# Key projections two batches ahead before the values in two cross attentions

### What is the reference?

```python
q = _split_heads(query @ Wq.T + bq, B)
k = _split_heads(key @ Wk.T + bk, B)
v = _split_heads(value @ Wv.T + bv, B)
scores = jnp.einsum('bhqd,bhkd->bhqk', q, k) / math.sqrt(HEAD_DIM)
scores = jnp.where(mask[:, None, :, :] == 0, NEG_INF, scores)   # first cross attention only
attn = jax.nn.softmax(scores, axis=-1)
out = jnp.einsum('bhqk,bhkd->bhqd', attn, v)
```

### What does the change do?

In both cross attentions the keys of batch `s + 2` take the place of its values inside batch `s`, and the values come last, on PE, ACT and DVE alike; SyncE issues the key copies ahead of the next context load and the next maximum rows. The keys and values of the layer's third batch move out of batch `s0` into the stretch ahead of it. POOL splits the third context before it makes the first `q2b`, and ACT before its first `q1b`. The copies into `q1` wait for the upper half of the queries alone. In x1, the work on the bias (`oH`, `oL`, `bo`) comes earlier, in banks 4 and 2. The number of matmuls, evictions and DMAs is the same.

```diff
@@ sync
                     def queries(j, *which):
                         n = PAIRS * int(x[1]) + j
-                        sp.wait_ge(sem("x_qL"), n + 1)
                         for to, i, half in (("q1", 0, 0), ("q1", 1, 0), ("q2", 0, 1)):
                             if to not in which:
                                 continue
+                            sp.wait_ge(sem("x_qL" if half else "x_qH"), n + 1)
...
+                    contexts(s0 + 2)
                     queries(0, "q1", "q2")
-                    contexts(s0 + 2)
                     keys(s0 + 1)
...
                     queries(1, "q1")
+                    keys(s0 + 2)
                     for s in range(s0, s0 + B):
...
                         max_rows(s, 1)
+                        if t and t + 2 < B:
+                            keys(s + 2)
                         if t + 3 < B:
                             contexts(s + 3)
                         if t + 1 < B:
                             max_rows(s + 1, 0)
-                        if t + 2 < B:
-                            keys(s + 2)
@@ gpsimd
                     lower_queries(0)
-                    g.wait_ge(sem("quarter"), 1)
-                    block_queries(s0)
                     if l == "x0":
                         penalty(1)
                     split_context(s0 + 2)
+                    g.wait_ge(sem("quarter"), 1)
+                    block_queries(s0)
                     lower_queries(1)
@@ scalar
                     for m in range(KH):
                         upper_keys(s0 + 1, m, 6 - m)
-                    block_queries(s0)
                     context_values(s0 + 1, 0, 4)
                     context_values(s0 + 1, 2, 3)
                     split_context(s0 + 2)
...
+                    block_queries(s0)
                     queries(1, 7)
+                    for m in range(KH):
+                        upper_keys(s0 + 2, m, 6 - m)
+                    context_values(s0 + 2, 0, 4)
+                    max_rows(s0, 0)
+                    context_values(s0 + 2, 2, 3)
                     block_queries(s0 + 1)
-                    context_values(s0 + 2, 0, 6)
-                    max_rows(s0, 0)
-                    context_values(s0 + 2, 2, 5)
...
                         exponentials(s, 1)
                         if t and t + 2 < B:
-                            context_values(s + 2, 0, 7)
+                            upper_keys(s + 2, 0, 7)
                         exponentials(s, 2)
                         if t and t + 2 < B:
-                            context_values(s + 2, 2, 7)
+                            upper_keys(s + 2, 1, 7)
                         exponentials(s, 3)
                         if t + 1 < B:
                             max_rows(s + 1, 0)
                         exponentials(s, 4)
-                        if t + 2 < B:
-                            upper_keys(s + 2, 0, 7)
+                        if t and t + 2 < B:
+                            context_values(s + 2, 0, 7)
                         exponentials(s, 5)
-                        if t + 2 < B:
-                            upper_keys(s + 2, 1, 7)
+                        if t and t + 2 < B:
+                            context_values(s + 2, 2, 7)
@@ vector
-                    maxima(s0, range(XH))
+                    maxima(s0, range(0, 4))
+                    lower_keys(s0 + 2, 0, 6)
+                    maxima(s0, range(4, 6))
+                    lower_keys(s0 + 2, 1, 5)
+                    maxima(s0, range(6, XH))
...
-                        maxima(s + 1, range(0, 5))
+                        maxima(s + 1, range(0, 4))
                         if l == "x1" and even is not None and even:
                             normalize(l, even - 1, lambda b: res[:, b])
+                        if t and t + 2 < B:
+                            lower_keys(s + 2, 0, 7)
+                        maxima(s + 1, [4])
                         if t:
                             outputs(s - 1)
+                        maxima(s + 1, range(5, 7))
+                        if t and t + 2 < B:
+                            lower_keys(s + 2, 1, 7)
                         if l == "x0" and even is not None:
                             residual(even)
-                        maxima(s + 1, range(5, 11))
+                        maxima(s + 1, range(7, 12))
                         if l == "x0" and even is not None:
                             normalize(l, even, lambda b: res[:, b])
-                        maxima(s + 1, [11])
-                        if t + 2 < B:
-                            lower_keys(s + 2, 0, 7)
                         maxima(s + 1, range(12, XH))
-                        if t + 2 < B:
-                            lower_keys(s + 2, 1, 7)
@@ tensor
-                    maxima(s0, 0, 1, 2, 3)
-                    values(s0 + 2, 0, 6)
+                    maxima(s0, 0, 1)
+                    keys(s0 + 2, 0, 6)
+                    maxima(s0, 2, 3)
+                    keys(s0 + 2, 1, 5)
                     maxima(s0, 4, 5)
-                    values(s0 + 2, 1, 6)
-                    maxima(s0, 6, 7, 8)
+                    values(s0 + 2, 0, 4)
+                    maxima(s0, 6, 7)
+                    values(s0 + 2, 1, 4)
+                    maxima(s0, 8, 9)
                     max_rows(s0, 0)
-                    maxima(s0, 9, 10, 11)
-                    values(s0 + 2, 2, 5)
-                    maxima(s0, 12, 13, 14, 15)
+                    values(s0 + 2, 2, 3)
+                    maxima(s0, *range(10, XH))
...
                         if t and t + 2 < B:
-                            values(s + 2, 0, 7)
+                            keys(s + 2, 0, 7)
                         maxima(s + 1, 4)
-                        if t and t + 2 < B:
-                            values(s + 2, 1, 7)
                         if t:
                             outputs(s - 1)

                         unit(2, 5, 6)
                         maxima(s + 1, 7)
                         if t and t + 2 < B:
-                            values(s + 2, 2, 7)
+                            keys(s + 2, 1, 7)
...
                         unit(4, 10, 11)
-                        if t + 2 < B:
-                            keys(s + 2, 0, 7)
+                        if t and t + 2 < B:
+                            values(s + 2, 0, 7)
                         maxima(s + 1, 12)
+                        if t and t + 2 < B:
+                            values(s + 2, 1, 7)
                         attend(s, 0)

                         unit(5, 13, 14)
                         maxima(s + 1, 15)
-                        if t + 2 < B:
-                            keys(s + 2, 1, 7)
+                        if t and t + 2 < B:
+                            values(s + 2, 2, 7)
```

More of the change, by code:

```diff
@@ L774, in split_outputs @@
                         nc.scalar.activation(xa["oH"][:].rearrange("p b t q -> p (b t q)"), PB[:, 3, 0:400], ACT.Copy).then_inc(sem("x1_oH"), 1)
+                    if l == "x1":
+                        act.wait_ge(sem("x1_oTp"), 1)
+                        nc.scalar.activation(xa["oH"][:, 0], PB[:, 4, 0:ST].rearrange("p (t q) -> p t q", t=KH), ACT.Copy).then_inc(sem("x1_oH"), 1)
                     queries(0, 7)
@@ L782, in _ @@
                     split_context(s0 + 2)
-                    if l == "x1":
-                        act.wait_ge(sem("x1_oTp"), 1)
-                        nc.scalar.activation(xa["oH"][:, 0], PB[:, 5, 0:ST].rearrange("p (t q) -> p t q", t=KH), ACT.Copy).then_inc(sem("x1_oH"), 1)
+                    block_queries(s0)
                     queries(1, 7)
+                    for m in range(KH):
[3 more added lines that the diff above has]
+                    context_values(s0 + 2, 2, 3)
                     block_queries(s0 + 1)
-                    context_values(s0 + 2, 0, 6)
-                    max_rows(s0, 0)
-                    context_values(s0 + 2, 2, 5)
                     for s in range(s0, s0 + B):
@@ L1131, in _ @@
                     s0 = B * int(l[1])
+                    if l == "x1":
+                        dve.wait_ge(sem("x1_oH"), 1)
+                        nc.vector.tensor_tensor(xa["oL"][:, 0], PB[:, 4, 0:ST].rearrange("p (t q) -> p t q", t=KH),
+                                                xa["oH"][:, 0].bitcast(F32), ALU.subtract).then_inc(sem("x1_oL"), 1)
                     for n in range(3):
@@ L1188, in _ @@
                     if l == "x1":
-                        dve.wait_ge(sem("x1_oH"), 1)
-                        nc.vector.tensor_tensor(xa["oL"][:, 0], PB[:, 5, 0:ST].rearrange("p (t q) -> p t q", t=KH),
-                                                xa["oH"][:, 0].bitcast(F32), ALU.subtract).then_inc(sem("x1_oL"), 1)
                         dve.wait_ge(sem("x1_yp"), 1)
-                        nc.vector.tensor_tensor(xa["bo"], PB[0:S, 4, 0:D], rowv("x1o", D, S), ALU.add).then_inc(sem("x1_bo"), 1)
-                    maxima(s0, range(XH))
```

(12 more changed lines are left out.)

### What did one profiled run look like?

One profiled execution on the slowest core, in us unless ns is written; L12 is line 12 of the kernel. 1 busy time (PEld: TensorE's weight loads), 2 busy tenths in 40 slices (PEclk: granted clock), 3 DMA queues, 4 the chain that ended last, 5 costly groups with the idle time before them and its releaser, 6 DMA issues.

```text
span 1081.1 us, 16712 instructions
## 1 busy us (share of the span) xinstructions
PE 852.9 (79%) x6304; PEld 763.6 (71%) x6304; DVE 590.0 (55%) x1134; ACT 377.8 (35%) x669; POOL 378.3 (35%) x229
## 2 busy tenths in 40 slices
PE   4997667877775959999776989885876877768994
PEld 3887556766664959999665768675665756658994
DVE  3766443434342362787676766655533444327786
ACT  3433434344423441355011131224344444413331
POOL 2522502343520422252045496954023231033441
PEclk9978688888877879999888999998888888859998
DMA  6101332223212210110010000014124221011110
GB/s 198 46 0 48 84 79 63 65 69 99 54 56 73 80 39 6 73 52 27 1 35 1 1 1 0 20 35 120 39 71 106 72 66 43 2 44 45 44 44 31
DMA packets 33398, 54.89 MB, mean 51 GB/s; under 512 B 6972, under 2 KB 26204, under 8 KB 32208
## 3 DMA queue, kind: packets, MB, share of 16 engines
q1 hardware_dynamic: 32790, 51.31, 16.6%
q10 hardware_dynamic: 542, 2.68, 0.8%
HBM read 30.34 MB, written 0.82 MB: 29 GB/s over the span
## 4 chain that ended last, share of the span: by engine, by line
PE 58%; DVE 15%; issue 6%; DMA 6%; SPq 6%; POOL 4%; ACT 4%; DVEq 0%; POOLq 0%; ACTq 0%
PE PB L1439 32%; PE PB L1605 5%; PE PB L1648 4%; DMA k<-ksL 3%; PE PB L1880 3%; PE PB L1632 3%; PE PB L1633 3%; SPq L271 2%; PE PB L1861 2%; SPq L291 2%; PE PB L1630 2%; SPq L284 1%; DVE xn L964 1%; DVE kg L1319 1%; DMA q2b<-xmr 1%
## 5 line engine op out<-in xcount | busy, mean ns | idle before, releaser
L1605 PE MATMUL PB<-k,q1b 128*100 128x362 f32 x256 | 101.1, 406 | 85.6 <-DMA k<-ksL 70.4
L762 ACT ACTIVATE xp<-PB 128x800 f32<-128x800 f32 (+1 forms) x96 | 80.5, 839 | 171.7 <-PE PB L1633 171.5
L1605 PEld LDWEIGHTS PB<-k,q1b 128*100 128x100 f32 x256 | 48.2, 190 | 106.5 <-DMA k<-ksL 73.1
L1149 DVE TENSOR_REDUCE xmx<-PB 100x1 fp32r<-100x361 f32 x128 | 66.3, 531 | 69.6 <-PE PB L1605 67.7
L1632 PE MATMUL PB<-q1b,k 128*128 128x400 f32 (+1 forms) x192 | 76.2, 397 | 6.9 <-DMA q2b<-xmr 5.2
L1146 DVE CUSTOM_DVE_ANT_0 slotH<-PB,pen 100x361 fp32r<-100x361 f32 x64 | 34.2, 534 | 83.2 <-PE PB L1605 82.7
L1251 DVE TENSOR_TENSOR hL<-h,hH 128x400 fp32r<-128x400 f32 x64 | 62.9, 995 | 22.2 <-ACT hH L850 22.2
L1633 PE MATMUL PB<-q2b,k 128*128 128x400 f32 (+1 forms) x192 | 74.7, 389 | 0.0
L549 POOL TENSOR_TENSOR vp<-a1v,rows 100x4096 f32<-100x4096 f32 x8 | 68.5, 8561 | 1.9 <-ACT a1v L879 1.9
L423 POOL TENSOR_TENSOR cL<-craw,cH 128x768 fp32r<-128x768 f32 x16 | 29.0, 1810 | 110.7 <-ACT cH L644 110.6
L1439 PE MATMUL PB<-xH,slotH 128*128 128x256 f32 (+3 forms) x136 | 43.2, 318 | 26.3 <-DVE xL L1040 13.8
(11 more groups left out here) (290 smaller groups left out, 2549.9 us busy)
## 6 DMA issues: line engine op xcount, KB each, us to landing
k<-ksH SPq DMA_DIRECT2D x64, 181.0 KB, 3.1
f0raw<-we_dram SPq DMA_DIRECT2D x8, 1024.0 KB, 4.8
craw<-ctxT_dram SPq DMA_DIRECT2D x16, 384.0 KB, 3.4
k<-ksL SPq DMA_DIRECT2D x32, 181.0 KB, 3.2
f1raw<-wf_dram SPq DMA_DIRECT2D x12, 384.0 KB, 3.2
q<-qstH SPq DMA_DIRECT2D x32, 100.0 KB, 2.4
wraw<-wx_dram SPq DMA_DIRECT2D x5, 512.0 KB, 3.6
q2b<-xmr SPq DMA_DIRECT2D x128, 0.8 KB
```

Of the source, the lines that this page charges most:

```text
L762: nc.scalar.activation(xa["p"][0:CHUNK[c], c, 2 * gp:2 * gp + 2].rearrange("p g j q -> p g (j q)"), PB[0:CHUNK[c], bank:bank + 2, 0:2 * ST ...
L1149: ins = nc.vector.tensor_reduce(at, sc, AX.X, ALU.max)
L1605: nc.tensor.matmul(PB[0:S, h % 2, 0:NK], xa["q1b"][s % 3][:, h % 4, h // 4], xa["k2"][s % 3][:, h // 4], start=True, stop=True).then_inc(s ...
```

### How fast was the old version?

| | |
|---|---|
| median of 3 runs | 1077.62 us (1077.19 to 1079.46) |
| profiled execution | 1082.95 us, span 1081.1 us |
| PE busy | 852.9 us, 79% |
| DVE busy | 590.0 us, 55% |
| POOL busy | 378.3 us, 35% |
| ACT busy | 377.8 us, 35% |
| mean granted TensorE clock | 0.872 |
| first cross attention, 114 to 344 us | 230 us, PE busy 166.91 us, granted clock 0.83 |
| second cross attention, 735 to 941 us | 206 us, PE busy 152.49 us, granted clock 0.83 |

### What did the forecast say?

TensorE, waiting for key copies, was taken to pace both cross attentions: 12 x (5.9 - 2.8 - 0.5) = 31 us, plus some 4 us for starts and clock, 35 us off 1077.6, gives 1043 us, 8 in 10 between 1024 and 1057.

### Faster or slower?

Faster: a run takes 1.3% less time than it did.

| | before | after |
|---|---|---|
| median | 1078.48 us (1077.19 to 1079.46, 4 runs) | 1064.70 us (1059.80 to 1067.10, 4 runs) |
| profiled execution, span | 1081.1 us | 1065.3 us |
| mean granted TensorE clock | 0.872 | 0.887 |
| both cross attentions, from the first maximum matmul to the end | 434.0 us | 417.1 us |
| of it TensorE busy, idle | 314.0, 120.0 us | 312.0, 105.1 us |

The ratio is 0.9874, with a 95% interval of 0.9845 to 0.9903: 13.8 us faster by the medians, where 35 us were forecast; 1064.7 us lies outside the range of 1024 to 1057.

The account below looks back on a forecast made before the run.

Parts of the forecast that it names:

- the key copies leave the path and `q1b` takes their place: At the 12 batch turns of both cross attentions, waits of 5.9 us for key copies become about 2.8 us for `q1b`.
- the context split is off the path: Behind the batch's last value eviction and `q1b`, the context split, 0.84 and 1.80 us, ends before the next keys want it.
- the maximum rows: Key copies now stand ahead of the next `xmr` copies, whose issue takes 2.97 us; 0.5 us a batch allowed as loss.
- The work itself stays the same: In both cross attentions, the change keeps the same matmuls, evictions and copies; keys come about half a batch earlier.
- starts and clock: A shorter start of each layer and fewer low-clock stretches after idle gain some 4 us.
- strongest way to the other side: Per batch, `xmr` rows 3 us later and shared bank stalling TensorE 1 us: about 48 us lost, 1091 us; slower 0.04.

Follow-up runs that it names:

- both orders: Lower key halves moved behind the maxima of heads 5 and 8 and block queries ahead of the fourth exponential, against the kernel after: 1016.71 us, ratio 0.9431 to before.

### Why the forecast of 35 us met 13.8 us

In these two layers each head of a batch has one maximum matmul on TensorE, into one of two score banks in turn, and one row maximum on the vector engine that frees the bank. A turn is the first maximum matmul of the next batch. The forecast was: the 12 waits for the key copies (5.9 us each) shrink to 2.8 us, held then by the scalar engine's block queries `q1b`; 0.5 us a batch is lost to later maximum rows; 4 us come from shorter starts and the clock.

- **Right: the key copies leave the path and `q1b` takes their place.** The change took the waits at the 12 turns from 70.4 to 35.5 us, 2.96 us each against 2.8 forecast. In one turn `q1b` was complete at 212.21 us and TensorE resumed at 212.31, and the same 0.10 us lie between the two at the other turns. With the scalar engine's block queries moved ahead of its fourth exponential, those waits went and the kernel took 1025.1 us instead of 1064.7. The estimate was good because it added up what stands behind the batch's last matmul in the scalar engine's own order.
- **Right: the context split is off the path.** TensorE waits nowhere in the batches for it, and the single wait of 3.0 us at the start of the first cross attention has gone.
- **Right in the sum by luck, wrong in the place: the maximum rows.** 0.5 us a batch made 6 us; the waits for them rose from 10.0 to 15.3 us. But the whole rise stood in the first batch of each layer (single waits of 5.0 and 5.2 us), where six key copies were issued just ahead of the rows. Issued behind them, these waits fell to 2.5 and 1.3 us.
- **Missing, and the main cause of the miss: the vector engine's order.** "The work itself stays the same" is true of the number of instructions. But the forecast followed the keys' new place through TensorE, the scalar engine and the DMA queue, and its sum has no term for the vector engine, which makes the lower half of the keys. These two evictions now stand ahead of the maxima of heads 4 and 7. There the vector engine waits for TensorE's key matmuls and the scalar engine's upper half (1.85 and 1.64 us idle in one batch), while TensorE can go on only when a score bank is read. The waits for maxima rose from 12.0 to 29.6 us: 17.6 us that were forecast as nothing. With these two evictions moved behind the maxima of heads 5 and 8 they were 10.4 us, and the kernel took 1041.3 us (1040.41 to 1042.50), 23.4 us less. That it comes close to the 1043 us forecast is chance: 10.8 us of it are a faster TensorE, of which the forecast counted little (4 us together with the starts). Before, the two stood ahead of the maximum of head 12 and behind that of head 15, and the matmul of head 14, which uses the bank of head 12, waited 0.9 us in all. In the first cross attention the residual and its statistics, moved by the change too, moved along with the second eviction in this run, in every other batch. The second cross attention, where nothing moved along, lost its 9.9 us at heads 6 and 9 down to 2.1 us and got shorter by 9.7 us (202.3 to 192.6).
- **About right in the sum: starts and clock, 4 us.** The wait of 3.0 us for the context split went at the start of the first cross attention, and TensorE's busy time in the two layers fell by 2.0 us, 5.0 us in all. The starts did less than that seems: up to the second product with the values the first cross attention got shorter by 6.0 us (45.2 to 39.2), but 4.1 us of it are its first turn, counted above; the second got shorter by nothing (36.1 both times), as its key wait turned into waits for `q1b` and the maximum rows.

Term by term, forecast and measured: the turns 37.2 and 34.9 us gained, the maximum rows 6 and 5.3 us lost, starts and clock 4 and 5.0 us gained, the maxima nothing and 17.6 us lost.

The idle time closes: 70.4 - 35.5 = 34.9 us gained at the turns, 17.6 us lost to the maxima, 5.3 us lost to the maximum rows, 3.0 us gained from the context split leave 15.0 us; TensorE's idle time in the two layers fell by 14.9 us (120.0 to 105.1), and 2.0 us less of busy time make the 16.9 us by which they are shorter. The rest of the kernel in that profile was 1.1 us longer, which gives the span's 15.8 us.

The Trainium skill, page "PSUM — Partial Sum Buffer", section "Engine vs sequencer instructions", says that the queues of ScalarE, VectorE and GpSimdE are strictly first in, first out. The trace agrees: the scores of head 7 were complete at 223.16 us, but their maximum began at 225.31 us, only behind the lower key half of 224.79 us, though the engine had been idle for 1.64 us ahead of it.

The forecast's strongest way to the other side, 3 us more a batch for the maximum rows and 1 us for the shared bank, didn't occur: in the batches after the first, the waits for the rows came to 0.6 us outside the layers' last two batches, and no wait of TensorE for the bank shared by keys and maximum rows stands in its waits after the change.

### What carries over to other kernels?

When a step is moved earlier in a software pipeline, price its place in every engine's program, not only on the engine that is the bottleneck: an eviction that waits for its matmul also holds up whatever stands behind it, here the maxima that free TensorE's two score banks. Put such an eviction a step or two behind the point where its input is made; two evictions of a batch moved by two heads each were worth 23.4 us here, more than the whole change as made. And when one wait is removed, look up what was ready only shortly before its end: here `q1b`, then the maximum rows.

### What did the runs show of the hardware that was not expected?

Removing idle time from TensorE gave nearly as much again in faster matmuls in two runs. With the two evictions moved, idle time fell by 13.7 us and the busy time of the same matmuls by 10.8 us; with the block queries moved, by 23.0 and 14.7 us. The granted clock in the first cross attention went from 0.82 before to 0.87, 0.90 and 0.91. It is a mean of two levels, full and half; one maximum matmul took between 322 and 623 ns in the same run:

```profile
L1614 PE MATMUL PB<-k,q1b x128: 322/388/623, 122.2 to 308.7; 128*100 128x362 f32 x128
```

The Trainium skill, page "TensorE: Matmul & The Clock Gate", Part 1, names the levels, 1.2 and 2.4 GHz. The trace agrees: the longest is 1.93 times the shortest.

It is no rule that each idle microsecond gives some back. From before to after idle time fell by 14.9 us and busy time by 2.0 us only, and with the key copies behind the rows idle time fell by 6.5 us and busy time rose by 0.8 us.

The granted clock is a mean over the whole stretch, idle time included, so it does not say how fast the matmuls were. Counted from the trace over both stretches, in us:

| | at the lower level | of it TensorE busy | of it TensorE idle |
|---|---|---|---|
| before | 157.5 | 107.6 | 49.9 |
| after | 114.2 | 91.8 | 22.4 |
| the two evictions moved | 84.7 | 69.6 | 15.1 |
| the block queries moved | 78.5 | 57.3 | 21.1 |
| the key copies behind the rows | 115.0 | 95.4 | 19.6 |

From before to after the clock rose by 0.05 and 0.03, but 27.5 of the 43.3 us less at the lower level were time in which TensorE stood idle and had no matmul to slow down. With the two evictions moved, 22.2 us less of busy time at the lower level went with 10.8 us less of busy time, about half, as the two levels would have it. Why the 15.8 us less from before to after gave only 2.0 us stays open.

A stretch of the first self attention, which no run changed, took 12.4 us in the profiles before, after, with the two evictions moved and with both orders, but 8.6 us in the other two. The chain that ended last calls it "issue"; in the kernel after

```profile
55.41 12.39 issue
```

and in the run with the key copies behind the rows

```profile
55.44 8.65 issue
```

But TensorE was not idle in it, and the view of stretches shows the difference; first the kernel after, then the run with the key copies behind the rows:

```profile
55.41:67.80 12.39, 12.39 (x92) 10.89 (x91) 5.17 (x13) 3.33 (x6) 0.35 (x1) 0.68 0.00 0
55.44:64.09 8.65, 8.03 (x88) 7.51 (x88) 5.17 (x13) 3.33 (x6) 0.35 (x1) 1.00 0.00 0
```

The vector engine and the scalar engine were busy for the same 5.17 and 3.33 us, and TensorE worked through about the same matmuls, 12.39 us at a granted clock of 0.68 and 8.03 us at 1.00. So in two executions out of six the clock stayed at its full level where it fell in the others, in the same code, and that was worth 3.7 us; why it fell in some and not in others is not shown. The runs of one kernel differ in the same way: after the change 1067.1 us came with a mean granted clock of 0.887, 1066.7 us with 0.889, 1062.7 us with 0.893 and 1059.8 us with 0.898. A difference of some 4 us between two profiles' spans should be looked for there first.
